# A new order of the routing block, and a token selection done tile by tile

## The chip, the cores and the metric

The kernel runs on one core of one Trainium2 chip. The metric is device time in microseconds (us) for one execution. TensorE (PE) does the matrix products, VectorE (DVE), ScalarE (ACT) and GpSimd (POOL) the rest, SyncE (SP) issues most of the transfers. Each engine works through its own list of instructions in order, and the engines meet only at semaphores. A wait therefore holds up everything that stands behind it on its engine.

## The reference

Two layers work on 2048 tokens of 512 numbers. The first is a gated linear attention and a mixture of 16 experts (two chosen per token, at most 256 tokens per expert) beside a shared expert. The second is a linear attention, and then a layer that works only on the 256 tokens with the highest router score:

```
scores = jnp.sqrt(jax.nn.softplus(logits))
_, idx = jax.lax.top_k(scores + gate_b, K)
pos = jnp.sum(onehot * (jnp.cumsum(onehot, axis=0) - 1), axis=1)
...
out = jnp.einsum('bhnd,bhde->bhne', Q, KV) * Z
x = x + out @ Wo + bo
...
scores = jnp.einsum('btd,d->bt', hidden_states, w_router)
_, idx = jax.lax.top_k(scores, k)
idx = jnp.sort(idx, axis=-1)
```

Here `hidden_states` is the layer-normalised x. Ties in the last selection go to the earlier token. The whole computation is in float32.

## The kernel before

The 2048 tokens lie as 16 tiles of 128 (one token per partition), four tiles to a block. One function after the other does one stage, each with a written list of instructions for every engine, and a barrier of all engines ends each stage. Nothing is planned by a program: the order in the code is the order on each engine.

**Routing and shared expert** (`route_and_shared`). TensorE computes the shared expert for blocks 0 to 2 (`shared_up`: the two input products g and u of three parts, `shared_down`: the output products), while VectorE finds the first choice (`choose(0)`), adds the shared output of block 0 to the rows (`add_shared`), finds the second choice, and then sets `chosen`. TensorE makes the two small prefix products ("before", L923 and L924) after four of the six input products of block 1. `give` then computes the destinations of a choice, and POOL scatters the 32 row tiles to DRAM with indirect transfers (L959). After those have landed, SyncE reads the rows of experts 0 and 1 (L768). A double barrier with a clearing of semaphores (`recycle`) follows.

**Experts** (`experts`). VectorE turns the rows of an expert (L1205), TensorE multiplies, and so on for 16 experts. The shared expert of block 3 is done at the end: part 0 (`shared_up(.., 0)`) between the output products of experts 14 and 15, parts 1 and 2 after them, then `shared_down`. Meanwhile POOL fetches expert outputs, VectorE adds them to the rows (`combine`, four tiles, two of them between the shared expert's products) and normalises block 0 for the next stage.

**Linear attention and selection** (`linear_attention`). For block n, TensorE spreads the inverses (`inverses`, L1682), VectorE multiplies them into the queries (`quotient`, L1767), and TensorE makes four output products, one per tile (L1708). They share three PSUM banks. VectorE adds each product to its rows and takes the mean and variance (`residual`, L1753 to L1758). The rest was done once per block of four tiles: POOL takes the reciprocal roots (L1598 to L1605), VectorE computes the shifts (L1775), ScalarE normalises four tiles (`norm`, L1617), VectorE takes the router scores (`score`, L1786, a product and sum of the normalised row with the router's weights), and ScalarE puts them on a diagonal (L1627), from which TensorE broadcasts them to all partitions (`spread`, L1665). The comparisons of block n follow one block later: VectorE compares each score with a row of scores and counts (L1799, L1811, L1805), ScalarE does 12 of them with a sign and a relu (L1637, L1643). TensorE sums the comparison results over partitions (`count`, L1674), with the counts of block n-2 after the output products of block n. SyncE stores the rows of a block in one transfer (L1568), after block 0 loads eight chunks of weights for the next stage (L1573), and stores base rows (x plus its normalised form) that POOL adds up (L1592) in two buffers (L1577). In the end the ranks are found and turned into 256 token numbers (L1838 to L1867).

**The layer on selected tokens** (`selected_layer`) starts with a fetch of the 256 stored rows.

Of the kernel before, what the change touches and what calls it, by code (L numbers as in the profile page):

```python
# [15 lines left out]
P = 128  # L16
T = 2048
# [752 lines left out]

def load_expert(k, sp, e, part, done):
    lo, hi = (0, W_UP) if part == "up" else (W_UP, W_ALL)
    sp.dma_start(k.w_expert[e % 2][:, lo:hi], k.io["w_expert"][e][:, lo:hi]).then_inc(done, 16)
# [23 lines left out]
def shared_up(k, pe, inner, n, m):  # L797
    up, _ = weights(k.w_shared)
    for h, what in enumerate("gu"):
        inner.free(pe, (what, n, m))  # L800
        b = k.ps[:, inner.bank((what, n, m)), :]
        up_product(pe, b, b[:, 0:BW // 2], up, k.x2nt[n], m, h, BW).then_inc(inner.filled, 1)


def shared_down(k, pe, outer, n, i, h_out, q):
# [3 lines left out]
    for m in range(FM):  # L809
        if i == 0:  # L810
# [57 lines left out]
def route_and_shared(k):  # L868
# [15 lines left out]
    for n in range(NB - 1):  # L884
        inner_n, outer_n = shared_tasks(n)
        turn_tasks += inner_n
        outer_tasks += outer_n + ([("before",)] if n == 0 else [])
    inner = Ring(k.sem, "inner", [4, 5, 6, 7], turn_tasks)
# [5 lines left out]
    with nc.Block() as block:  # L894
# [12 lines left out]
        def _(pe):  # L907
# [8 lines left out]
            for n in range(NB - 1):  # L916
                for m_ in range(FM):
                    if (n, m_) == (1, 2):

# [4 lines left out]
                        pe.matmul(b[:, E_:2 * E_], c(k, "ones"), m, start=True, stop=True).then_inc(outer.filled, 1)  # L924
                    shared_up(k, pe, inner, n, m_)
# [3 lines left out]
                for i in range(BT):  # L929
                    shared_down(k, pe, outer, n, i, s["h_out"], n * FM)  # L930

        @block.scalar
        def _(act):
# [9 lines left out]
            for n in range(NB - 1):  # L943
                for m_ in range(FM):
# [7 lines left out]
                    shared_silu(k, act, inner, n, m_, s, q)  # L952

# [12 lines left out]
        def _(dve):  # L966
# [76 lines left out]
            choose(0, first)  # L1043
            for i in range(BT):
                add_shared(0, i)
            hidden(1, 0)
            choose(1, second)
            dve.tensor_tensor(m, first, second, ALU.add).then_inc(s["chosen"], 1)
# [4 lines left out]
            hidden(1, 1)  # L1053
# [9 lines left out]
            give(0, first)  # L1063
            hidden(1, 2)
            give(1, second)
            for i in range(BT):
                add_shared(1, i)
            for n in range(2, NB - 1):
                for m_ in range(FM):
                    hidden(n, m_)  # L1070
                for i in range(BT):
                    add_shared(n, i)


def experts(k):
# [5 lines left out]
    inner_tasks, outer_tasks = shared_tasks(last_block)  # L1081
# [7 lines left out]
    with nc.Block() as block:  # L1089

        @block.sync
        def _(sp):

            sp.dma_start(k.xnt[:, 0:3 * KT * D], io["w_attention"][:, 0:3 * KT * D]).then_inc(k.attention_in, 16)
            for e in range(NE):
                if e + 2 < NE:
                    sp.wait_ge(s["xt_out"], e + 1)
# [22 lines left out]
        def _(pe):  # L1120
            def up(e):
# [3 lines left out]
                pe.wait_ge(s["xt_out"], e + 1)  # L1125
# [26 lines left out]
            shared_up(k, pe, inner, last_block, 0)  # L1152
# [5 lines left out]
            for i in range(BT):  # L1158
                shared_down(k, pe, outer, last_block, i, shared["h_out"], 0)

        @block.scalar
        def _(act):
# [32 lines left out]
            for m in range(FM):  # L1195
                shared_silu(k, act, inner, last_block, m, shared, m)

        @block.vector
        def _(dve):
            def turn(e):  # L1200
                p = e % 2
                dve.wait_ge(k.xe_in[p], 16 * quarters * (e // 2 + 1))
                if e >= 2:
                    dve.wait_ge(s["gu_full"], FM * (e - 1))
                dve.transpose(k.xet[p].rearrange("p j (b i) -> p b j i", i=SUB),  # L1205
                              k.xe[p].rearrange("p b (j d) -> p b j d", d=SUB)).then_inc(s["xt_out"], 1)

            turn(0)
            turn(1)
# [19 lines left out]
            for m in range(FM):  # L1229
                shared_hidden(k, dve, inner, last_block, m, shared, m)  # L1230
                if m:
                    for i in range(2 * (m - 1), 2 * m):
                        combine(k, dve, i)
# [257 lines left out]
def linear_attention(k):  # L1491
# [10 lines left out]
    kvo, router, junk, diagonal, base = put(KT, D), put(D), put(D), put(BT, P), put(2, D)  # L1502
# [6 lines left out]
    stats, mv, rstd, ve, shift = tiny(BT, 6), tiny(BT, 2), tiny(BT), tiny(BT), tiny(BT)  # L1509
    mean_square = tiny(BT)  # L1510
    chosen, total, place, past = tiny(NT), tiny(NT), tiny(NT), tiny(NT)
    found = tiny(ST)
    PARTS = NB + 1
    one, tied = put(1).bitcast(BF16)[:, 0:1], put(P)

    on_scalar = (0, BT, 2 * BT, 0)

    def comparisons(n):  # L1520

        return ([("act" if u < on_scalar[n] else "dve", u, n * BW, (n + 1) * BW, False) for u in range(n * BT)] +
                [("dve", u, u * P, (n + 1) * BW, True) for u in range(n * BT, (n + 1) * BT - 1)])

    def numbered(n, engine):

# [886 lines left out]
```

## Time and profile before

| what | value |
|---|---|
| time, median of 3 runs | 1142.77 us (1142.71 to 1144.14) |
| the profiled execution's own time | 1138.39 us |
| its span, first to last instruction | 1136.6 us |
| TensorE busy | 1029.5 us (91%) |
| VectorE busy | 469.6 us (41%) |
| ScalarE busy | 259.5 us (23%) |
| POOL busy | 186.9 us (16%) |
| mean granted clock of TensorE | 0.958 of 2.4 GHz |

The span is shared by all engines. A busy share is an average over stages, so it doesn't say what a change in one stage is worth. The trace is read by stage: routing ends at about 312 us of the span, the experts at 597, the sums of the linear attention at 776, the linear attention with the selection at 911, and the last layer at 1136.

### The profile page before, as it was taken

How to read it: one execution, taken by the hardware profiler on the slowest of the kernel's cores; microseconds unless marked ns; L12 is line 12 of the kernel's file. 1: busy time of each engine (PE TensorE's matmuls, PEld its weight loads, DVE VectorE, ACT ScalarE, POOL GpSimd, SP SyncE). 2: the span in 40 equal slices, each digit the busy share in tenths (PEclk: the TensorE clock that was granted, in tenths of full speed). 3: DMA queues.
4: the chain of work that ended last, by engine and by line, in shares of the span. 5: the costliest groups of instructions: out<-in, count | busy, mean ns of one | idle time of the engine just before them, and what ended most of it. 6: DMA issues, size and time to landing. Idle time of an engine off the chain costs nothing. (4 is left out here: it accounts for less than half of the span.)

```text
span 1136.6 us, 10816 instructions
## 1 busy us (share of the span) xinstructions
PE 1029.5 (91%) x3920; PEld 603.0 (53%) x3920; DVE 469.6 (41%) x974; ACT 259.5 (23%) x551; POOL 186.9 (16%) x240
## 2 busy tenths in 40 slices
PE   6799899999979999999999999998877469898998
PEld 3444444644467666677534444444323258675775
DVE  5585855556222222221053333104566935772001
ACT  2215243610001121211112111111114422452000
POOL 2212111003700000000035624310024310000000
PEclk9899999999989999999999999999989579998999
DMA  9700000302577666675233202000384534222440
GB/s 356 292 1 0 1 1 0 141 19 84 197 242 227 211 215 216 224 220 174 65 120 112 74 3 72 0 1 28 68 265 111 149 121 145 78 93 75 148 148 18
DMA packets 52997, 133.93 MB, mean 118 GB/s; under 512 B 5280, under 2 KB 21920, under 8 KB 50256
## 3 DMA queue, kind: packets, MB, share of 16 engines
q1 hardware_dynamic: 42784, 106.43, 29.7%
q0 software_dynamic: 5664, 18.35, 4.8%
q10 hardware_dynamic: 4496, 8.46, 1.9%
q8 instruction: 31, 0.51, 0.2%
q14 instruction: 22, 0.18, 0.1%
HBM read 95.20 MB, written 38.29 MB: 117 GB/s over the span
## 5 line engine op out<-in xcount | busy, mean ns | idle before, releaser
L746 PE MATMUL ps<-arena 128*128 128x256 f32 x640 | 142.5, 382 | 9.1 <-DVE arena L1205 9.1
L746 PEld LDWEIGHTS ps<-arena 128*128 128x128 f32 x640 | 122.4, 192 | 33.0 <-issue 16.8
L2105 PE MATMUL ps<-arena,xnt 128*128 128x256 f32 x448 | 102.3, 387 | 4.2 <-DVE arena L2252 2.8
L2105 PEld LDWEIGHTS ps<-arena,xnt 128*128 128x128 f32 x448 | 86.7, 195 | 19.8 <-issue 5.8
L1144 PE MATMUL ps<-arena 128*128 128x512 f32 (+1 forms) x192 | 86.7, 600 | 0.0
L1262 POOL DMA_INDIRECT arena<-expert_out,small x32 | 34.6, 1081 | 270.7 <-DMA expert_out<-arena 261.6
L1708 PE MATMUL ps<-arena 128*128 128x512 f32 x128 | 64.2, 657 | 15.1 <-DVE rows L1753 15.1
L1218 DVE TENSOR_TENSOR arena<-ps,arena 128x256 f32<-128x256 f32 x32 | 13.6, 424 | 138.4 <-ACT arena L1171 138.4
L746 PE MATMUL ps<-xnt,arena 128*128 128x512 f32 x160 | 69.7, 592 | 0.0
L463 PE MATMUL ps<-arena,xnt 128*128 128x512 f32 x128 | 58.3, 600 | 2.1 <-DVE arena L662 1.9
L455 PE MATMUL ps<-arena 128*128 128x512 f32 x128 | 57.3, 595 | 1.0 <-ACT arena L384 1.0
L1391 PE MATMUL ps<-arena,rows 128*128 128x512 f32 x128 | 57.4, 592 | 0.0
L1144 PEld LDWEIGHTS ps<-arena 128*128 128x128 f32 (+1 forms) x192 | 35.2, 189 | 41.5 <-issue 41.5
L1420 PE MATMUL ps<-xnt,arena 128*128 128x512 f32 x128 | 56.9, 592 | 0.0
L1414 PE MATMUL ps<-arena,xnt 128*128 128x512 f32 x128 | 55.6, 592 | 0.0
L1708 PEld LDWEIGHTS ps<-arena 128*128 128x128 f32 x128 | 26.1, 211 | 51.5 <-issue 30.9
L746 PEld LDWEIGHTS ps<-xnt,arena 128*128 128x128 f32 x160 | 30.3, 190 | 37.4 <-issue 37.3
L1455 DVE TENSOR_TENSOR arena<-ps,arena 128x512 f32<-128x512 f32 x16 | 11.1, 691 | 93.5 <-PE ps L1420 93.3
L812 PE MATMUL ps<-arena 128*128 128x512 f32 (+1 forms) x96 | 45.1, 620 | 4.0 <-DVE arena L854 4.0
L463 PEld LDWEIGHTS ps<-arena,xnt 128*128 128x128 f32 x128 | 23.5, 190 | 35.9 <-issue 28.9
L959 POOL DMA_INDIRECT expert_in<-rows,small x32 | 31.4, 980 | 67.9 <-DVEq L1009 58.4
L1420 PEld LDWEIGHTS ps<-xnt,arena 128*128 128x128 f32 x128 | 24.3, 190 | 30.6 <-issue 30.6
(317 smaller groups left out, 1392.1 us busy)
## 6 DMA issues: line engine op xcount, KB each, us to landing
xnt<-in_chunks_dram SPq DMA_DIRECT2D x48, 512.0 KB, 3.4
arena<-in_w_expert_dram SPq DMA_DIRECT2D x16, 1408.0 KB, 6.4
arena<-in_w_expert_dram SPq DMA_DIRECT2D x16, 768.0 KB, 5.2
rows_kept<-rows SPq DMA_DIRECT2D x4, 2052.0 KB, 12.5
expert_in<-arena SPq DMA_DIRECT2D x1, 8192.0 KB, 33.9
arena<-expert_in SPq DMA_DIRECT2D x64, 128.0 KB, 6.4
expert_out<-arena ACTq DMA_DIRECT2D x16, 512.0 KB, 6.5
out_dram<-arena SPq DMA_DIRECT2D x16, 256.0 KB, 2.0
```

What stands on the lines that cost most here:

```text
L455: mm = pe.matmul(ps[:, i, :], ot[:, i % 2, j, :], w_og[:, j, :], start=False, stop=(j == KT - 1))
L463: pe.matmul(ps[:, i, :], xnt[n % 2][:, j, i * P:(i + 1) * P], w_ig[:, j, :], start=(j == 0), stop=False)
L746: mm = pe.matmul(out, w[:, j, lo:lo + P], x[:, j, :], start=(j == 0), stop=(j == KT - 1))
L812: mm = pe.matmul(k.ps[:, outer.bank(("down", n, i)), :], k.h_shared[n % 2][0:FROWS[m], m, i * P:(i + 1) * P], down[0:FROWS[m], m, :], star ...
L959: pool.indirect_dma_start(out=k.expert_in[:, :], out_offset=bass.IndirectOffsetOnAxis(ap=k.give[slot][:, t:t + 1], axis=0), in_=rows[:, t, ...
L1144: mm = pe.matmul(ps[:, down_bank[a], :], k.he[p][0:FROWS[m], m, a * P:(a + 1) * P], w[0:FROWS[m], m, :], start=(m == 0), stop=(m == FM - 1))
L1262: pool.indirect_dma_start(out=k.taken[q % 8], out_offset=None, in_=k.expert_out[:, :], in_offset=bass.IndirectOffsetOnAxis(ap=k.take[slot] ...
L1391: mm = pe.matmul(ps[:, j, :], rows[:, t, D + j * P:D + (j + 1) * P], kt[:, t % 2, :], start=(t == 0), stop=(t == NT - 1), skip_group_check ...
L1414: mm = pe.matmul(bank(("Q", n, m)), w_q[:, j, m * P:(m + 1) * P], xnt[n % 2][:, j, :], start=(j == 0), stop=(j == KT - 1))
L1420: mm = pe.matmul(bank(("K", n, i)), xnt[n % 2][:, j, i * P:(i + 1) * P], w_k[:, j, :], start=(j == 0), stop=(j == KT - 1))
L1708: mm = pe.matmul(bank(("out", n, i)), out_t[n % 2][:, m, i * P:(i + 1) * P], kvo[:, m, :], start=(m == 0), stop=(m == KT - 1))
L2105: mm = pe.matmul(bank((what, i))[:, hh * SEL:(hh + 1) * SEL], chunk(what, i)[:, j, hh * P:(hh + 1) * P], ht[:, j, :], start=(j == 0), stop ...
```

## The change

1. Routing. Both choices come before `add_shared` of block 0, and `chosen` with them. TensorE makes the "before" products after the first input product of block 1. `give(0)` and `give(1)` move up, with `hidden(1, 0)` between them and `hidden(1, 1)`, `hidden(1, 2)` behind.
2. The first part of the shared expert's block 3 (16 products) moves from the experts to the end of routing, with its silu and product. So do the turnings of the rows of experts 0 and 1, which now stand before the barriers. At the end of the experts, all four `combine` come after the last `hidden`.
3. Selection. Statistics, reciprocal root, shift, score, normalisation, diagonal and broadcast are done per tile. The score is no longer taken from the normalised row: it is (x·w - mean·sum(w))·rstd, with x·w computed in `residual`. A score is compared with "is_ge", only against earlier tiles and its own. ScalarE compares tiles 4 to 15 with block 0. TensorE broadcasts and counts in the loop, per tile. Rows are stored per tile (16 transfers in place of 4). Some setup is added ahead of the loop (a memset, a zeroing, three small operations, and a sum over the router's weights), and the slot numbers are kept in bf16.

The core of the diff:

```
         def _(pe):
             for n in range(NB - 1):
                 for m_ in range(FM):
-                    if (n, m_) == (1, 2):
+                    if (n, m_) == (1, 0):
+                        shared_up(k, pe, inner, n, m_, "g")
                         pe.wait_ge(s["chosen"], 1)
...
+            shared_up(k, pe, inner, NB - 1, 0)
...
             choose(0, first)
+            choose(1, second)
+            dve.tensor_tensor(m, first, second, ALU.add).then_inc(s["chosen"], 1)
             for i in range(BT):
                 add_shared(0, i)
...
+            for e in range(2):
+                dve.wait_ge(k.xe_in[e], 16 * (P // SUB))
+                turn_expert(k, dve, e)
+            hidden(NB - 1, 0)
...
-            shared_up(k, pe, inner, last_block, 0)
             down(NE - 1)
...
+            for m in range(1, FM):
+                shared_hidden(k, dve, inner, last_block, m, shared, m - 1)
+            for i in range(BT):
+                combine(k, dve, i)
```

SyncE in the linear attention:

```
             for n in range(NB):
+                for i in range(BT):
+                    t = n * BT + i
+                    sp.wait_ge(s["rms_out"], n + 1)
+                    sp.wait_ge(s["norm_out"], t + 1)
+                    sp.dma_start(k.kept[t * P:(t + 1) * P, :], rows[:, t, :]).then_inc(k.rows_stored, 16)
                 if n == 0:
                     sp.wait_ge(s["kvo_out"], KT)
                     for i in range(SLOTS):
```

POOL:

```
+            for t in range(NT):
+                n, i = divmod(t, BT)
+                pool.wait_ge(s["ln_stats"], t + 1)
...
+                if i == BT - 1:
...
+                if t >= 3:
+                    base_row(t - 3)
```

ScalarE:

```
+            def compare(u):
...
+                act.activation(compared["act"][q % 4], sign[:, q % 2, :].bitcast(BF16), ACT.Relu,
+                               accum_out=lower[:, u:u + 1]).then_inc(compared_out["act"], 1)
...
+            for t in range(NT):
+                spread_diagonal(t)
+                norm(t)
+                if t > BT:
+                    compare(t - 1)
+            compare(NT - 1)
```

TensorE:

```
+            def count_lower(u):
+                q = u - BT
+                pe.wait_ge(compared_out["act"], q + 1)
...
+            def counts(u):
+                for piece in banks(u):
+                    count(piece)
+                if u >= BT:
+                    count_lower(u)
...
                     if n + 1 < NB and i % 2 == 0:
                         inverses(n + 1, i)
                         inverses(n + 1, i + 1)
+                    t = n * BT + i
+                    if t >= 2:
+                        spread(t - 2)
+                    if t >= 3:
+                        for piece in near(t - 3):
+                            count(piece)
+                    if t >= 2:
+                        counts(t - 2)
```

VectorE:

```
+                dve.bn_aggr(mv[:, t, :], stats[:, i, :]).then_inc(s["ln_stats"], 1)
+                dve.tensor_tensor_reduce(junk, x, router, 1.0, 0.0, ALU.mult, ALU.add,
+                                         dot[:, t:t + 1]).then_inc(s["dot_out"], 1)
...
+            for t in range(NT):
+                n, i = divmod(t, BT)
+                residual(n, i)
+                if n + 1 < NB and i % 2 == 0:
+                    quotient(n + 1, i)
+                    quotient(n + 1, i + 1)
+                if t:
+                    score(t - 1)
+                if t >= 2:
+                    for piece in near(t - 2):
+                        compare(piece)
+                if t:
+                    for piece in banks(t - 1):
+                        compare(piece)
```

`score(t)` is three operations on one number per partition; it waits for POOL's reciprocal root of tile t (`ln_rstd`) and gives `score_out`, for which ScalarE's diagonal waits, and `shift_out`, for which its `norm(t)` waits. `near(u)` are the comparisons of tile u with its own block, `banks(u)` those with whole blocks from block 1 on.

## Rows read from the trace of the kernel before

**Rows 1.** timeline of TensorE (start us, us, engine, line; idle before)

```profile
249.69 13.90 PE L746 MATMUL ps<-xnt,arena 128*128 128x512 f32 x32
...
320.69 1.62 PE L746 MATMUL ps<-arena 128*128 128x256 f32 x3 [9.09 <-DVE arena L1205]
...
557.34 7.03 PE L746 MATMUL ps<-xnt,arena 128*128 128x512 f32 x16
...
597.41 1.94 PE L1404 MATMUL ps<-con,rows 128*128 128x128 f32 x16 [1.20 <-PEq L1089]
```

**Rows 2.** timeline of POOL, SyncE and VectorE between routing and experts

```profile
271.38 1.23 POOL L959 DMA_INDIRECT expert_in<-rows,small  x1 [58.42 <-DVEq L1009]
...
313.81 3.79 SPq L768 DMA_DIRECT2D arena<-expert_in  x8
...
319.30 2.37 DVE L1205 STREAM_TRANSPOSE arena<-arena 128x1024 f32<-128x1024 f32 x2 [6.97 <-PEq L186]
```

**Rows 3.** timeline of VectorE at the end of the experts

```profile
579.17 1.54 DVE L1281 SCALAR_TENSOR_TENSOR rows<-arena,small,rows 128x512 f32<-128x512 f32 x2 [2.05 <-DMA arena<-expert_out,small]
...
584.74 0.86 DVE L854 TENSOR_TENSOR arena<-ps,arena 32x256 f32<-32x256 f32 x2
```

**Rows 4.** timeline of TensorE in the linear attention, its output products

```profile
788.61 5.09 PE L1708 MATMUL ps<-arena 128*128 128x512 f32 x8
...
802.82 7.13 PE L1708 MATMUL ps<-arena 128*128 128x512 f32 x16
...
870.33 5.19 PE L1708 MATMUL ps<-arena 128*128 128x512 f32 x8 [3.17 <-DVE rows L1753]
```

**Rows 5.** timeline of VectorE in the linear attention

```profile
809.61 0.16 DVE L1775 SCALAR_TENSOR_TENSOR small<-small 128x4 f32<-128x4 f32 x1 [1.42 <-POOL small L1599]
...
813.31 0.69 DVE L1786 CUSTOM_DVE_ANT_0 arena<-rows,arena 128x512 f32<-128x512 f32 x1
...
813.93 0.69 DVE L1753 TENSOR_TENSOR rows<-ps,rows 128x512 f32<-128x512 f32 x1
...
815.48 0.67 DVE L1767 TENSOR_TENSOR arena<-ps,arena 128x512 f32<-128x512 f32 x1
...
816.36 0.69 DVE L1767 TENSOR_TENSOR arena<-ps,arena 128x512 f32<-128x512 f32 x1 [0.21 <-DVE arena L1767]
...
889.48 0.75 DVE L1799 TENSOR_SCALAR_CACHE_REDUCE arena<-ps,rows 128x512 bf16<-128x512 f32 x1 [0.26 <-DVE arena L1805]
...
901.30 0.24 DVE L1838 TENSOR_REDUCE small<-small 128x16 f32<-128x80 f32 x1 [0.21 <-DVE arena L1805]
```

**Rows 6.** timeline of ScalarE in the linear attention and after it

```profile
864.24 0.40 ACT L1627 ACTIVATE arena<-con,rows 128x128 f32<-128x128 f32 x1 [1.27 <-DVE rows L1786]
...
869.53 0.69 ACT L1637 ACTIVATE arena<-ps,rows 128x512 bf16<-128x512 f32 x1 [3.12 <-DVEq L1807]
...
870.79 0.19 ACT L1643 ACTIVATION_READ_ACCUMULATOR arena<-arena 128x1 f32 x1
...
878.81 2.93 ACT L1617 ACTIVATE rows<-rows,small 128x512 f32<-128x512 f32 x4 [3.85 <-DVE small L1775]
...
911.27 1.28 ACT L2025 ACT_TABLE_LOAD   x1 [11.22 <-PEq L1558]
```

**Rows 7.** timeline of SyncE, and the landing times of the same line L1573

```profile
814.47 6.71 SPq L1573 DMA_DIRECT2D xnt<-in_chunks_dram  x8
...
DMA to landing us min/median/max: 13.3/13.9/15.7
```

**Rows 8.** the page, part 6 (KB each, median us to landing)

```profile
rows_kept<-rows SPq DMA_DIRECT2D x4, 2052.0 KB, 12.5
```

**Rows 9.** timelines of POOL and VectorE, base rows

```profile
860.68 2.96 POOL L1592 TENSOR_TENSOR arena<-rows 128x512 f32<-128x512 f32 x2
...
900.64 2.48 POOL L1592 TENSOR_TENSOR arena<-rows 128x512 f32<-128x512 f32 x2 [10.15 <-DMA out_dram<-arena]
...
860.71 1.81 DVE L1786 CUSTOM_DVE_ANT_0 arena<-rows,arena 128x512 f32<-128x512 f32 x1
```

More of the change, by code:

```diff
@@ L1063, in _ @@
             give(0, first)
+            hidden(1, 0)
+            give(1, second)
+            hidden(1, 1)
             hidden(1, 2)
-            give(1, second)
             for i in range(BT):
@@ L1080, in experts @@
     last_block = NB - 1
[L1081 removed]
+    _, outer_tasks = shared_tasks(last_block)
+    inner_tasks = [(what, last_block, m) for m in range(1, FM) for what in "gu"]
     inner = Ring(k.sem, "last_inner", [4, 5, 6], inner_tasks)
@@ L1228, in _ @@
                     turn(e + 2)
[L1229 to L1233, printed above, removed]
+            for m in range(1, FM):
+                shared_hidden(k, dve, inner, last_block, m, shared, m - 1)
+            for i in range(BT):
+                combine(k, dve, i)
             normalise(k, dve, 0)
@@ L1668, in count, with spread @@
-            def count(engine, q, u, start, end, own):
-                pe.wait_ge(compared_out[engine], q + 1)
-                which = compared[engine][q % len(compared[engine])]
-                for t in range(start // P + own, end // P):
-                    at = t * P - start
-                    mm = pe.matmul(ps[:, 4, t:t + 1], which[:, at:at + P], one, start=(u == 0 and t == 1),
-                                   stop=(u == t - 1), skip_group_check=True)
-                mm.then_inc(counted[engine], 1)
+            def spread(t):
+                pe.wait_ge(s["diagonal_out"], t + 1)
+                if t % BT:
+                    pe.wait_ge(compared_out["dve"], place_of["own", t - 1, t // BT] + 1)
+                pe.matmul(ps[:, t // BT, t % BT * P:(t % BT + 1) * P], c(k, "ones"), diagonal[:, t % BT, :], start=True,
+                          stop=True).then_inc(s["broadcast"], 1)
@@ new lines, in count @@
+            def count(piece):
+                q = place_of[piece]
+                _, u, _ = piece
+                start, end = columns(piece)
+                pe.wait_ge(compared_out["dve"], q + 1)
+                for t in range(start // P, end // P):
+                    at = t * P - start
+                    mm = pe.matmul(ps[:, 4, t:t + 1], compared["dve"][q % 8][:, at:at + P], one, start=(q == 0),
+                                   stop=(u == NT - 1), skip_group_check=True)
+                mm.then_inc(counted["dve"], 1)
@@ new lines, in _ @@
+            score(NT - 1)
+            for piece in near(NT - 2) + banks(NT - 1) + near(NT - 1):
+                compare(piece)
+            dve.wait_ge(compared_out["dve"], len(order))
+            done(dve.tensor_reduce(ahead, higher, AX.X, ALU.add))
+            dve.wait_ge(compared_out["act"], NT - BT)
+            done(dve.tensor_tensor(after, after, lower, ALU.subtract))
+            done(dve.tensor_tensor(ahead, ahead, after, ALU.add))
+            dve.wait_ge(counted["dve"], len(order))
```

317 lines of the change are left out of this document (140 added, 177 removed).

## The prediction

> **What bounds the kernel now.** I read the page's busy shares first, then for each stage the change touches the timeline of every engine, looking for what TensorE waits on. Two places leave it idle. Between routing and experts it stands for 9.09 us (the idle in brackets before 320.69) [rows 1]: POOL's scatter begins at 271.38, its 32 transfers last until 312, and only then does SyncE issue the row reads (313.81, for 3.79 us) and the barrier let VectorE turn them (319.30) [rows 2]. The linear attention with its selection lasts from 788.61, its first output product [rows 4], to 911.27, where the next stage begins [rows 6]. Two adjacent products take 7.13 us there, so one takes 3.5, and 16 would take 57 of those 123 us [rows 4]. The remainder is block-wise chains, in which TensorE waits, and a tail: VectorE finishes comparing at about 901.1 (901.30 starts the sum) [rows 5], and 10.2 us later the stage ends.
>
> **Routing.** The shared expert's 32 instructions from 249.69 (two per product) take 13.90 us, 0.43 each; "before" stood behind 32 of them and now stands behind 8 [rows 1]. `chosen` is ready by then (the second choice no longer waits behind block 1), so the destinations and the scatter come 24 x 0.43 = 10.3 us sooner: scatter from 261 to 302, rows read and landed before TensorE is done at 311.4. Nothing waits there any more. In its place TensorE runs part 0 of block 3: 16 instructions, 6.9 us as in the experts (7.03 at 557.34) [rows 1], to 318.4, then VectorE's product of it, 0.9 us, and the barriers. From SyncE's end at 317.6 to VectorE's start at 319.30 these cost 1.7 us [rows 2]. Experts start at 321.1 instead of 320.7: +0.4 us, with 6.9 us of their work done.
>
> **End of the experts.** The output product of expert 15 and all behind it come 6.9 us sooner, but the four `combine` now stand behind the last `hidden`, which ended at 585.6 (584.74 + 0.86) and will end 6.9 us sooner, at 578.7, less some 1.4 us for which it had been queued behind two of them (they begin at 579.17 and last 1.54 and 0.87 us each, the second pair over at 584.0; estimate): 577.3 [rows 3]. VectorE's work from the first combine (579.17 [rows 3]) to the end of the stage (barrier until 597.41 [rows 1]) was 18.2 us, 1.8 of it that `hidden`. The other 16.4 now follow in one piece: 593.7, a gain of 3.7 in place of 6.9. TensorE, done at 586.5, idles 7 us and restarts slowly, which costs about 1.6 us by the difference of a product after a stall (5.19) and without (3.5) [rows 4]. Sum of the first two parts: -0.4 + 3.7 - 1.6 = 1.7, say a gain of 1.8 us. Bounds: a gain of 6.5 (all work moved out pays) and a loss of 1 (barriers a microsecond longer, twice).
>
> **Setup of the selection.** The added operations before the first `quotient` are a sum over 512 columns (no such row; 0.69 for one over two inputs at 813.31 as its upper neighbour) and five tiny ones (0.16 each at 809.61, with their wait 0.2) [rows 5], 1.7 us, of which 1 us lay idle: +0.75. At the end two more tiny ones, against cheaper bf16 slots: nothing.
>
> **The loop, tile by tile.** Here the chains per block go, and if each engine simply ran its own list, the tile would cost what VectorE has to do: residual 1.55 us (813.93 to 815.48), x·w 0.70, two quotients 1.76 on six even tiles (815.48 to 816.36 is one), a score 0.4, near comparisons 0.7, whole-bank ones 0.7 each (889.48) [rows 5], about 5 us. But one wait closes a ring. TensorE's iteration t makes the output product t, then ends with `counts(t - 2)`, which from t = 6 on waits for ScalarE's comparison of tile t - 2. ScalarE has that behind `norm(t - 1)`. `norm(t - 1)` waits for `shift_out` of tile t - 1, which VectorE gives in `score(t - 1)`, and that stands behind `residual(t)`, which needs the product t just made. Product t + 1 is queued on TensorE behind the wait, and with it everything VectorE does next. So nothing of a tile lies beside the product of the next. One turn, from the end of product t:
>
> - VectorE: pick-up 0.05, residual 1.55, x·w 0.70, the first two score operations 0.21 + 0.18 [rows 5]: 2.7 us.
> - ScalarE: diagonal 0.40, norm 2.93 / 4 = 0.73, comparison 1.45 (869.53 to 870.79 + 0.19) [rows 6]: 2.6 us.
> - TensorE: count 0.2, and product t + 1. After such a gap it runs slowly at first: 5.19 us after an idle time of 3.17, 5.09 for the first of all, against 3.5 in the middle of work [rows 4]. I take 5.15.
>
> That is 10.65 us, and 12.4 on an even tile with quotients (+1.76). From product 6 to product 15 there are nine turns, three of them with quotients (t = 6, 8, 10): 3 x 12.4 + 6 x 10.65 = 101 us. Product 3 ends at 806.4 before (half of the 7.13 us from 802.82 [rows 4]), so at 807.2 with the setup. Tiles 3, 4 and 5 go at VectorE's pace of about 4.6 us: product 6 ends at 821.
>
> **The queues.** The base row of tile 2 on POOL waits for the store of tile 0, which SyncE issues only after four row stores and eight chunk loads. The chunks' issues took 6.71 us and each landed 13.3 to 15.7 us after its own [rows 7], and transfers of this queue end behind those before them: the base row at 900.64 waited 10.15 us for its store [rows 9], a row store taking 12.5 us [rows 8]. That frees POOL at about 836, and the reciprocal root of tile 6, queued behind it, comes at 837, where VectorE asks for it at 836: +0.8 us. Without the ring it would ask at 828 and lose 9. Later stores have slack in a loop this slow.
>
> **Tail.** Product 15 ends at 821 + 101 + 0.8 = 923. VectorE and ScalarE finish two more comparisons each behind one another, 9.7 us (2.7, then twice 2.6 on ScalarE, and the last near pieces), then the 10.2 us: 943. The other ending is POOL's: roots at 928, row stores landed 12.5 us later plus a late fourth, at 942, and behind them two base rows (1.3 us each, 2.96 for two at 860.68 with a collision [rows 9]) and their stores: 945. The later counts. The stage ends at 945 against 911.27: a loss of 33.7 us.
>
> By the row at 860.71 an x·w sort of operation took 1.81 us in place of 0.69 while POOL's base rows ran [rows 9]. The Trainium skill (SBUF — State Buffer, "Who interferes with whom") says that a VectorE instruction with two SBUF inputs and a GpSimd instruction that reads SBUF shut each other out for a whole instruction. The trace agrees with it. Here x·w follows the statistics before POOL can start, and only the tiny score operations of even tiles meet a base row, at most 1.27 us in three to nine turns. By that rule the time would be up to 4 to 11 us longer, by the undisturbed rows it is the sum as it stands. I keep the sum and put 4 us into the range.
>
> **Sum.** 33.7 - 1.8 = 31.9 us. The profiled execution took 1138.39 us, so it would take 1170.3. The median of the timed runs is 4.4 us above that execution, and I expect the same of the new kernel: 1142.77 + 31.9 = 1174.7, forecast 1175.
>
> **Rivals.**
> (a) The ring closes, and the clock stays at its lower level through whole products: 6.9 us each (twice 3.5) instead of 5.15, 9 x 1.75 = 15.8 us more, 1190. For it: an engine idle half of the time. Against: both restarts in rows 4 gained speed within the product.
> (b) The faster side: the ring does not bind. ScalarE's comparison would have to be done before TensorE asks, and the tiles run at 5 us with 0.5 for collisions. Then VectorE finishes its comparisons at about 885, with the 9 us stall of the queues in it, POOL's ending closes the stage at 898, 13.5 us sooner, with the 1.8 us: 1142.8 - 15.3 = 1127.5. For it: the work per engine sums to this. Against: the order of the four lists, in which I find no slack. It decides at the point where the wait in `counts` is met before the product is over.
> (c) The ring binds but TensorE keeps its full clock, 3.5 us a product: 9 x 1.65 = 14.9 us less, 1160. Against it: 3.17 us of idle time was enough for a slow restart, and the gap here is 5.5.
> (d) The changes cancel: the ring costs little and the ends gain little, 1143. I see no mechanism for just that.
>
> **How the numbers follow.** The forecast with small deviations 0.60, (a) 0.13, (c) 0.14, (b) 0.11, (d) 0.02. A difference under 0.2% (2.3 us) can't be told from none. Faster: 0.11; same: 0.02; slower: 0.87. The range from 1156 to 1193 holds the forecast's case and (a) and (c), widened by 4 us for the collisions, the gain of 6.5 us as a bound of the first parts, and leaves out (b) and (d).
>
> **What would show it.** In the changed kernel's timeline of TensorE, from product 7 on, an idle time of 5 to 6 us (7 on even tiles) before each product, ended by ScalarE's relu, and products of 5.2 us. If the gaps between products are under 1 us and VectorE is full, (b) is right. The experts should start near 321 with an idle time of 2.6 us, and the next stage near 593.7. The scatter should start near 261. The prediction falls if the output products from 7 on are 6 us apart or less.

## The result and the profile after

The changed kernel took 1180.53 us (median, 1179.69 to 1189.07) against 1142.8 (median of four executions; the 1142.77 above is that of three of them): a ratio of 1.035 with a 95% interval of 1.032 to 1.037, so 3.5% slower. Its profiled execution took 1179.69 us, with a span of 1177.9.

The page of the kernel after, busy shares, granted clock in 40 slices, and one group (busy and mean ns | idle before it):

```profile
PE 1046.4 (89%) x3936; PEld 612.4 (52%) x3936; DVE 467.6 (40%) x1017; ACT 259.8 (22%) x551; POOL 197.9 (17%) x265
...
PEclk9899999999999999999989999989677769999999
...
L1693 PE MATMUL ps<-arena 128*128 128x1 bf16 x48 | 3.2, 171 | 58.5 <-ACT arena L1651 58.5
```

L1693 is the count in `count_lower`. TensorE stands 58.5 us ahead of it, all of it ended by ScalarE's relu (L1651), and in the slices from 824.6 us on, where this waiting lies, the granted clock reads 6 to 7 tenths (8 and 9 in the two slices of the stage before them). The stage between SyncE's first load and its first load for the next stage lasts 178.2 us; it lasted 135.0 before.

Timeline of SyncE of the kernel after (start, us, engine, line), the row reads ahead of the experts and the first loads of this stage and of the next:

```profile
303.20 4.15 SPq L768 DMA_DIRECT2D arena<-expert_in  x8
...
773.74 0.33 SPq L1576 DMA_DIRECT2D arena<-in_eps_rows_dram  x1
...
951.97 0.81 SPq L1989 DMA_DIRECT2D small<-in_ln_dram  x2
```

The row reads answer to the 313.81 of [rows 2]: 10.6 us sooner. The landing times of its 16 base-row stores, from the view of that one line (L1592):

```profile
DMA to landing us min/median/max: 2.0/2.8/17.2
```

Timeline of TensorE of the kernel after (idle before, in brackets); L1733 is the output product, eight instructions each:

```profile
311.07 7.03 PE L746 MATMUL ps<-xnt,arena 128*128 128x512 f32 x16
320.52 4.76 PE L746 MATMUL ps<-arena 128*128 128x256 f32 x14 [2.42 <-PEq L186]
...
593.30 3.56 PE L1416 MATMUL ps<-con,rows 128*128 128x128 f32 x16 [7.28 <-PEq L1105]
...
816.03 3.68 PE L1733 MATMUL ps<-arena 128*128 128x512 f32 x8
826.63 0.27 PE L1693 MATMUL ps<-arena 128*128 128x1 bf16 x4 [5.37 <-ACT arena L1651]
826.76 6.35 PE L1733 MATMUL ps<-arena 128*128 128x512 f32 x8
843.58 0.27 PE L1693 MATMUL ps<-arena 128*128 128x1 bf16 x4 [10.24 <-ACT arena L1651]
843.71 6.41 PE L1733 MATMUL ps<-arena 128*128 128x512 f32 x8
...
857.17 6.51 PE L1733 MATMUL ps<-arena 128*128 128x512 f32 x8
...
868.91 5.76 PE L1733 MATMUL ps<-arena 128*128 128x512 f32 x8
...
881.73 6.18 PE L1733 MATMUL ps<-arena 128*128 128x512 f32 x8
...
893.15 5.59 PE L1733 MATMUL ps<-arena 128*128 128x512 f32 x8
...
903.97 5.30 PE L1733 MATMUL ps<-arena 128*128 128x512 f32 x8
...
914.51 5.15 PE L1733 MATMUL ps<-arena 128*128 128x512 f32 x8
...
924.76 0.27 PE L1693 MATMUL ps<-arena 128*128 128x1 bf16 x4 [4.61 <-ACT arena L1651]
924.89 5.08 PE L1733 MATMUL ps<-arena 128*128 128x512 f32 x8
```

The first two rows answer to [rows 1]: the idle time of 9.09 us ahead of the experts is 2.42, and 7.03 us of their work is done. The third is the next stage, 4.1 us sooner than in [rows 1] and 1.6 us slower in its first 16 instructions. The others are products 6 to 15. From product 1 to product 6 the timeline shows one wait of TensorE, of 0.66 us; from product 7 on each product follows a count that waits, 4.6 to 4.8 us, 5.3 to 5.4 where the turn has quotients, and 10.24 once.

One turn can be read row by row, from the end of product 14 (919.66). Timeline of VectorE of the kernel after:

```profile
919.70 0.69 DVE L1779 TENSOR_TENSOR rows<-ps,rows 128x512 f32<-128x512 f32 x1 [5.57 <-PE ps L1733]
...
922.08 0.16 DVE L1805 SCALAR_TENSOR_TENSOR rows<-arena 128x1 f32<-128x1 f32 x1
922.16 0.15 DVE L1807 SCALAR_TENSOR_TENSOR arena<-arena 128x1 f32<-128x1 f32 x1
```

Timeline of ScalarE, the same turn:

```profile
922.28 0.40 ACT L1637 ACTIVATE arena<-con,rows 128x128 f32<-128x128 f32 x1 [7.96 <-DVE rows L1805]
922.59 0.80 ACT L1630 ACTIVATE rows<-rows,arena 128x512 f32<-128x512 f32 x1
923.29 0.66 ACT L1646 ACTIVATE arena<-ps,rows 128x512 bf16<-128x512 f32 x1
923.99 0.63 ACT L1651 ACTIVATE arena<-arena 128x512 bf16<-128x512 bf16 x1
```

Residual at 919.70, score done by 922.3, diagonal, norm, and the two halves of the comparison (its sign and its relu) by 924.6; the count starts at 924.76 and product 15 at 924.89. No link of the chain has slack, and nothing else lies in it.

Timeline of POOL of the kernel after: the scatter, the queue's stall in the turn from product 7 to 8, and the last base rows:

```profile
260.75 1.23 POOL L970 DMA_INDIRECT expert_in<-rows,small  x1 [48.15 <-DVEq L1020]
...
837.65 1.26 POOL L1604 TENSOR_TENSOR arena<-rows 128x512 f32<-128x512 f32 x1 [19.33 <-DMA out_dram<-arena]
838.99 0.19 POOL L1610 TENSOR_SCALAR arena<-arena 128x1 f32<-128x1 f32 x1
839.26 0.55 POOL L1611 TENSOR_TENSOR arena<-arena,con 128x1 f32<-128x1 f32 x1
...
947.86 2.54 POOL L1604 TENSOR_TENSOR arena<-rows 128x512 f32<-128x512 f32 x2 [10.57 <-DMA out_dram<-arena]
```

Timeline of VectorE: the first combine, that stall, and its end of the stage:

```profile
577.35 1.54 DVE L1293 SCALAR_TENSOR_TENSOR rows<-arena,small,rows 128x512 f32<-128x512 f32 x2 [0.25 <-DVE arena L860]
...
839.92 1.13 DVE L1805 SCALAR_TENSOR_TENSOR rows<-arena 128x1 f32<-128x1 f32 x1 [4.42 <-POOL arena L1611]
...
936.12 1.19 DVE L1805 SCALAR_TENSOR_TENSOR rows<-arena 128x1 f32<-128x1 f32 x1
...
951.30 0.17 DVE L1899 CAST small<-small 128x2 uint32<-128x2 f32 x1
```

POOL stood 19.33 us for the store of tile 0, the root of tile 6 was queued behind its base row, and VectorE waited 4.42 us for it. At the end POOL is done at 950.4 and VectorE at 951.5, half a microsecond ahead of the next stage: VectorE's end is the later, by 1 us.

### The profile page after: what moved, and what is told of

Read it like the earlier page. It is cut to its first block and busy times, and to the rows that moved or that the text cites. A ratio compares the mean times of both kernels' runs of the same rounds, so it can differ in the third digit from the quotient of the medians.

```text
span 1177.9 us, 10991 instructions
## 1 busy us (share of the span) xinstructions
PE 1046.4 (89%) x3936; PEld 612.4 (52%) x3936; DVE 467.6 (40%) x1017; ACT 259.8 (22%) x551; POOL 197.9 (17%) x265
## 5 line engine op out<-in xcount | busy, mean ns | idle before, releaser
L746 PEld LDWEIGHTS ps<-arena 128*128 128x128 f32 x640 | 122.6, 192 | 26.1 <-issue 10.1
L1733 PE MATMUL ps<-arena 128*128 128x512 f32 x128 | 79.8, 783 | 0.0
L455 PE MATMUL ps<-arena 128*128 128x512 f32 x128 | 57.3, 596 | 1.0 <-ACT arena L384 1.0
L1693 PE MATMUL ps<-arena 128*128 128x1 bf16 x48 | 3.2, 171 | 58.5 <-ACT arena L1651 58.5
L1733 PEld LDWEIGHTS ps<-arena 128*128 128x128 f32 x128 | 31.5, 258 | 38.5 <-issue 37.2
L746 PEld LDWEIGHTS ps<-xnt,arena 128*128 128x128 f32 x160 | 30.4, 190 | 37.3 <-issue 37.3
```

Source lines behind the costliest of these rows:

```text
L455: mm = pe.matmul(ps[:, i, :], ot[:, i % 2, j, :], w_og[:, j, :], start=False, stop=(j == KT - 1))
L746: mm = pe.matmul(out, w[:, j, lo:lo + P], x[:, j, :], start=(j == 0), stop=(j == KT - 1))
L1733: mm = pe.matmul(bank(("out", n, i)), out_t[n % 2][:, m, i * P:(i + 1) * P], kvo[:, m, :], start=(m == 0), stop=(m == KT - 1))
```

## The experiments

Nine of the twelve change the kernel after. Three start from the kernel before: the routing and experts' end alone, the selection alone, and one with the chunks ahead. Executions differ by up to 5 us in the first layer already, whose code is the same in all (the shared expert's first product starts between 218.47 and 223.72), so beside each ratio to the kernel before stands the length of the stage in the profiled execution, read as above. It varies too: 135.0, 134.7 and 137.4 us for the selection as it was.

| kernel | median us | ratio, 95% | stage us |
|---|---|---|---|
| after | 1180.5 | 1.035 (1.032 to 1.037) | 178.2 |
| counts two tiles later | 1127.4 | 0.986 (0.983 to 0.990) | 124.3 |
| ScalarE compares first | 1132.1 | 0.992 (0.990 to 0.994) | 126.9 |
| TensorE kept busy in the wait | 1168.4 | 1.024 (1.020 to 1.027) | 165.0 |
| chunks behind block 0's stores | 1179.4 | 1.031 (1.027 to 1.035) | 171.3 |
| chunks ahead of all stores | 1175.1 | 1.027 (1.024 to 1.031) | 172.5 |
| routing and experts' end alone | 1141.3 | 0.999 (0.997 to 1.001) | 137.4 |
| selection alone | 1185.8 | 1.038 (1.035 to 1.040) | 179.1 |
| counts later, chunks behind | 1129.1 | 0.987 (0.985 to 0.989) | 124.4 |
| the same, combines as before | 1126.2 | 0.984 (0.982 to 0.986) | 125.0 |
| counts later, chunks ahead | 1116.8 | 0.978 (0.976 to 0.981) | 111.6 |
| the same, combines as before | 1112.6 | 0.974 (0.972 to 0.976) | 112.5 |
| before, chunks ahead | 1141.7 | 0.998 (0.996 to 1.000) | 134.7 |

**Is it the ring? Open it on TensorE.** The counts of ScalarE's comparisons are taken two tiles later; the number of instructions is the same.

```
-                if u >= BT:
-                    count_lower(u)
+                if u - 2 >= BT:
+                    count_lower(u - 2)
...
+            for u in range(NT - 2, NT):
+                count_lower(u)
```

> The changed kernel, with TensorE counting ScalarE's comparison of a tile two tiles later (iteration t counts tile t-4 instead of t-2). Ring theory (the wait for ScalarE's comparison puts VectorE, ScalarE and the next product in a row, 10.3 to 13.6 us a turn): the gaps before the products go, a tile takes 5 to 6 us, the stall behind the eight chunk loads (about 10 us) becomes the largest wait, and the time falls to 1125 to 1135 us. Rival (the work of a tile itself, or the POOL and SyncE queues, set the pace): it stays above 1165 us.

1127.4 us: 53 us less than the kernel after, and faster than before. TensorE's timeline around the one place where it still stands long between products, and its group of the count in this stage:

```profile
824.15 3.68 PE L1733 MATMUL ps<-arena 128*128 128x512 f32 x8
...
840.41 0.76 PE L1674 MATMUL ps<-arena,con 128*128 128x128 f32 x2 [11.52 <-DVE arena L1825]
...
841.17 5.72 PE L1733 MATMUL ps<-arena 128*128 128x512 f32 x8
847.13 3.68 PE L1733 MATMUL ps<-arena 128*128 128x512 f32 x8
```

```profile
L1693 PE MATMUL ps<-arena 128*128 128x1 bf16 x48 | 2.9, 164 | 0.6 <-ACT arena L1651 0.6
```

Its timelines of VectorE and of POOL, the longest wait of each in the loop:

```profile
838.46 1.13 DVE L1807 SCALAR_TENSOR_TENSOR rows<-arena 128x1 f32<-128x1 f32 x1 [12.10 <-POOL arena L1611]
```

```profile
836.18 1.26 POOL L1604 TENSOR_TENSOR arena<-rows 128x512 f32<-128x512 f32 x1 [18.69 <-DMA out_dram<-arena]
```

The 58.5 us of waiting are 0.6, and the products are 3.68 us, but for the one behind the stall. That stall, 4.42 us in the kernel after, is now 12.10: with the ring open, the queue is the next limit.

**Open it on ScalarE instead.** TensorE's list stays. ScalarE's comparison moves ahead of the next diagonal.

```
+                if t > BT:
+                    compare(t - 1)
                 spread_diagonal(t)
                 norm(t)
-                if t > BT:
-                    compare(t - 1)
```

> Kernel after with one edit on ScalarE: the comparison of tile t-1 stands ahead of the diagonal and norm of tile t instead of behind them; TensorE's list is as in the kernel after. This cuts the ring at its other place: the comparison that TensorE waits for is then behind score(t-1 of the turn before), over while the product before runs. Ring theory: the waits before the products at L1693 go to under 1 us from product 7 on, products return to 3.7 us, and the time is within 4 us of the kernel with the counts deferred, 1127.4 (so 1124 to 1132); ScalarE's comparison, now ahead of norm, delays shift and base rows by at most 1.5 us a tile, hidden. Rival: the time was lost because TensorE's own list holds counts between products, wherever ScalarE's comparison stands (the wait at the compared value moves but does not go): then 1165 or more. Second rival, a partial cut: the slow products of the first turns keep the clock low and it ends at 1140 to 1150.

```profile
L1693 PE MATMUL ps<-arena 128*128 128x1 bf16 x48 | 3.0, 166 | 4.8 <-ACT arena L1651 4.8
```

The wait of 58.5 us in this group of TensorE is 4.8 in all, and 48 us of the time are gone. So it is the closed chain that costs, not the place of the counts in TensorE's list. The waits are not all under 1 us, as was expected: the longest left at L1693 are 1.50 and 1.15. The ratio is 0.5% above that of the kernel with later counts, and the median 4.7 us, just outside what was expected; the stage is 2.6 us longer, which is no more than the stages of the old selection differ. The rest is open.

**How much of a turn is the clock?** Nine products of 256 columns into an unused part of a PSUM bank are issued ahead of each wait.

```
             def count_lower(u):
                 q = u - BT
+                if u < NT - 2:
+                    for _ in range(9):
+                        pe.matmul(ps[:, 4, 256:512], c(k, "ones"), k.qt[:, 0, 0:256], start=False,
+                                  stop=False, skip_group_check=True)
```

> The changed kernel, with nine 256-column products into unused columns of a PSUM bank added on TensorE ahead of each of ten waits for ScalarE's comparison (about 3.9 us at full clock, inside a wait of 4.6 to 5.4 us). Ring theory with the clock as one term of a turn: the products after the wait take 3.5 to 3.6 us instead of 5.1 to 6.5, the turns shrink by 1.6 to 2.9 us, nine of them, and the time falls by 15 to 22 us, to about 1162 us. Rival (the product's length lies outside the path, since VectorE is what is late): no change, 1180 us.

TensorE's timeline with the added work; the lines of the count and the product are L1697 and L1737:

```profile
844.59 0.27 PE L1697 MATMUL ps<-arena 128*128 128x1 bf16 x4 [9.18 <-ACT arena L1651]
...
904.23 0.25 PE L1697 MATMUL ps<-arena 128*128 128x1 bf16 x4 [0.74 <-ACT arena L1651]
904.35 3.68 PE L1737 MATMUL ps<-arena 128*128 128x512 f32 x8
913.14 0.25 PE L1697 MATMUL ps<-arena 128*128 128x1 bf16 x4 [0.61 <-ACT arena L1651]
```

This turn is 8.9 us in place of 10.4, its product 3.68 in place of 5.15. 12 us are gone and 41 of the ring's 53 are left: the slow products are the smaller part of the loss, the chain itself the larger. It is less than the 15 to 22 us expected. The first row shows why: in the turn with the queue's stall TensorE still waits 9.18 us, so that what product 7 saves (2.7 us) is waited out, and product 8 behind that wait still takes 6.26 us. The seven products behind it save 13.8 us together, and the stage is 13.2 us shorter.

**The queue, with the ring closed.** The eight chunk loads are issued behind the base-row stores of block 0, and in a second kernel, whose edit is shown, ahead of the first row store, behind the same wait for `kvo_out`, at about 782.

```
+            sp.wait_ge(s["kvo_out"], KT)
+            for i in range(SLOTS):
+                sp.dma_start(k.xnt[:, i * CH:(i + 1) * CH], io["chunks"][i]).then_inc(k.chunk_in[i], 16)
             for n in range(NB):
...
-                if n == 0:
-                    sp.wait_ge(s["kvo_out"], KT)
-                    for i in range(SLOTS):
-                        sp.dma_start(...)
```

> The changed kernel, with the eight chunk loads issued behind the base-row stores of block 0 instead of ahead of them. Ring theory: only the turn of tile 7 had the queue's stall in it (TensorE idle 10.24 us there instead of some 5.4), so the time falls by 4 to 6 us, to 1175 us, and all other turns stay. Rival (transfers queued ahead of the base rows hold up the whole loop through POOL): it falls by 15 us or more, below 1166 us.

> Kernel after with nothing but the eight chunk loads ahead of the first row store (ring closed, counts as they are). Theory: only the turn from product 7 to product 8 changes, whose wait is 10.24 us; it falls to the 5 us of its neighbours, 5 us less: 1174 to 1177. Rival: the queue is hidden behind the ring altogether, 1179 to 1182. If the time fell by over 10 us, the ring would not be what bounds this kernel and my reading of the kernel with counts deferred would be wrong.

Chunks behind: the wait of 10.24 us ahead of product 8 is 4.88 and the stage is 6.9 us shorter, but the median is only 1.1 us less, not told apart from that of the kernel after. Its profiled execution came to the stage 5.1 us later and left it with 3.6 us more to go, both in code that is the same: on the whole time this gain is not shown. Chunks ahead, TensorE's timeline:

```profile
827.71 0.27 PE L1692 MATMUL ps<-arena 128*128 128x1 bf16 x4 [5.37 <-ACT arena L1650]
...
839.42 0.26 PE L1692 MATMUL ps<-arena 128*128 128x1 bf16 x4 [4.88 <-ACT arena L1650]
```

The turn is 11.71 us in place of 16.95 (826.63 to 843.58), 5.2 less, the stage 5.7, the median 5.4. So in the changed kernel the stall cost 5.2 us.

**The queue, with the ring open.** Both places again, on top of the later counts.

> Kernel after with the counts of ScalarE's comparisons two tiles later, and the eight chunk loads behind the four base-row stores of block 0 instead of ahead of them. In the kernel with the counts deferred alone VectorE waited 12.1 us once for POOL's root of a tile, POOL standing 18.7 us for a store that landed behind the chunks. Theory (this stall is on the path once the ring is open): the wait goes to under 2 us, the stage ends 8 to 12 us sooner, time 1116 to 1120. Rival: another limit takes its place (the last blocks' stores and TensorE's list), 1123 to 1128, within measurement of the 1127.4 without this edit. In the kernel after with its ring closed the same edit removed some 7 us of the stage in the profile.

> Kernel after with the counts deferred by two tiles and the eight chunk loads ahead of the first row store (behind the same wait for kvo_out) instead of behind the row stores of block 0. With the chunks behind the base-row stores the stall only moved: VectorE waited 10.24 us at 858.15 in place of 12.10 at 838.46, since the base-row stores of block 1 then stood behind the chunks. Theory (any store issued within some 14 us behind the chunks lands late, and POOL's root of the next tile is queued behind the base row that waits for it): with the chunks issued at about 782, 28 us ahead of the first row store, no store meets them, the large waits of VectorE for L1611 fall to under 2 us, and the time is 1117 to 1121. Rival: the stall comes from the four row stores and four base-row stores themselves (12.5 us each to landing) and not from the chunks: it stays at 5 us or more somewhere and the time is 1123 to 1128.

Behind the stores of block 0 nothing is gained (1129.1 against 1127.4 us): the rival holds, 1 us above its range. VectorE's timeline with the chunks behind:

```profile
858.15 1.15 DVE L1807 SCALAR_TENSOR_TENSOR rows<-arena 128x1 f32<-128x1 f32 x1 [10.24 <-POOL arena L1611]
```

POOL's timeline with the chunks ahead, and the landing times of that kernel's base-row stores:

```profile
824.79 1.27 POOL L1603 TENSOR_TENSOR arena<-rows 128x512 f32<-128x512 f32 x1 [5.87 <-DMA out_dram<-arena]
...
844.47 1.31 POOL L1603 TENSOR_TENSOR arena<-rows 128x512 f32<-128x512 f32 x1 [5.81 <-DMA out_dram<-arena]
```

```profile
DMA to landing us min/median/max: 2.0/4.8/9.0
```

With the chunks behind, the stall has only moved, from 838.46 to 858.15: now the stores of block 1 stand behind the chunks. With them ahead, no store takes over 9.0 us (17.2 in the kernel after), POOL's waits are under 6.1 in the middle of the stage, VectorE nowhere waits as long as 1 us for a root, and the stage is 12.7 us shorter than with the later counts alone. The Trainium skill (DMA: Bandwidth & Descriptors, "Queues, rings and completion order") says that on each DMA engine the descriptors of one queue are consumed in the order of its ring. The landing times agree, a 256 KB store taking up to 17.2 us behind 4 MB of loads (18.9 with the later counts and the chunks behind) and 9.0 at most without them.

**The ends, and whether the parts add.**

> The kernel before with the changes of routing and of the experts' two ends alone; the selection is as before. By the forecast's sum: 1.8 us faster (by the changed kernel's trace, where the linear attention starts 2.5 us sooner, 2.5 us): 1140 to 1141 us. Rival (the moved work pays in full): 1136 us. Rival (it was nothing or a loss): 1143 us or more.

> Kernel before with only the new selection (function linear_attention of the kernel after and its wait count); routing and the end of the experts as before. Additivity: the ends alone measured -1.8 us, the stage start moved by 2.5 us in the trace, so 1180.5 + 1.8 to 2.5 = 1182 to 1183, ratio 1.034 to 1.037. Rival: the parts interact (the selection starts sooner after a busier or idler TensorE), then it differs from the kernel after by more than 4 us either way. The selection's stage by itself should last 178 us against 135 before.

The ends alone are 0.999 of the time before, the selection alone 1.038, and the whole change 1.035. The difference of the last two, 3.7 us, holds the 2.5 of the trace within its intervals. The medians lie further apart, 5.3 us (1185.8 and 1180.5), but the kernel before, timed beside each, differs by 1.1 as well. Nothing interacts that can be measured.

The gain of the ends, too small for these medians, shows in the traces once the first layer is taken out. From the shared expert's first product (219.15 before, 218.79 after) to SyncE's first load of this stage it is 557.1 us before and 554.95 after; it is 556.9 to 557.1 in the three kernels with the old ends, and 553.9 to 555.1 in the nine with the new order of both. So they gain 1.8 to 3.2 us.

Then the four `combine` back between the last two `hidden`, with chunks behind and with chunks ahead:

```
-            for m in range(1, FM):
-                shared_hidden(k, dve, inner, last_block, m, shared, m - 1)
-            for i in range(BT):
-                combine(k, dve, i)
+            shared_hidden(k, dve, inner, last_block, 1, shared, 0)
+            combine(k, dve, 0)
+            combine(k, dve, 1)
+            shared_hidden(k, dve, inner, last_block, 2, shared, 1)
+            combine(k, dve, 2)
+            combine(k, dve, 3)
```

> As the kernel with counts deferred and chunks late, and also the four combines at the end of the experts back between the last hidden products as before (the routing keeps its new order). Theory: the 7 us for which TensorE stood idle ahead of the norm's statistics and the slow restart (3.56 us for the 16 instructions in place of 1.94) go partly: 2 to 4 us less than the kernel without this edit, 1113 to 1117. Rival: the combines between only delay the last hidden product and its output, so the end of the experts moves by under 1 us and the time is the same as without it.

> The same with the four combines at the end of the experts between the last hidden products as before. On top of chunks behind the stores that edit was worth 2.9 us. Theory: the two gains add, 1114 to 1118, some 2% under the kernel before. Rival: with the queue free the end of the stage is bound by the last stores, and nothing is left of either: 1122 or more.

2.9 us and 4.2 us less. TensorE's timeline with the combines between (chunks behind):

```profile
591.58 1.94 PE L1418 MATMUL ps<-con,rows 128*128 128x128 f32 x16 [1.20 <-PEq L1105]
```

The idle time of 7.28 us and the slow restart are gone, and the next stage (L1418) begins at 591.58 in place of 592.84 without this edit: 1.3 us from the start and 1.7 from the restart (1.94 us in place of 3.64) make some 3.0 us, against 2.9 in the median. From the shared expert's first product to this stage's first load, as above, it is 550.5 and 550.1 us with the combines between, 3.4 and 4.0 less than without that edit. The last kernel, at 1112.6 us, is 2.6% faster than the kernel before.

**How much of that is the queue alone?**

> Kernel before with nothing but the eight chunk loads ahead of the first row store. It tells how much of the 2.6% of the fastest kernel belongs to the queue alone. Theory: before selects block by block, POOL's base rows waited for a store 1.50 us once in the middle (837.57) and no engine on the path stood behind it, so nothing is gained: 1141 to 1144. Rival: the chunks hold up block 0's stores and with them the norms of block 1, then 3 to 10 us less.

1141.7 us, 0.998 with an interval that touches 1: at most 0.4%, and the stage is 134.7 us in place of 135.0. Before the change, then, no engine on the path stood behind the base rows; POOL's wait in the middle of the stage is 0.81 us with this edit and 1.50 without it. The fastest kernel's gain needs the selection tile by tile, with its ring open.

## Why the prediction was right, and where it was off

The direction, the mechanism and the range held. Forecast 1175, measured 1180.5. Between profiled executions the difference is larger: 1170.3 was summed and 1179.69 measured. 9.4 us were missed, and part of it was given back because the median of the new kernel lies 0.8 us above its profiled execution, not the 4.4 taken over from the kernel before. 8.8 of the 9.4 lie in the end of this stage (951.97 for 943.2, which is 945 less the 1.8 gained), 0.6 in the last layer (225.9 us for 225.3).

**Routing.** Right: scatter at 260.75 for 261, experts at 320.52 for 321.1, idle 2.42 for 2.6. (The 311.4 at which TensorE was said to be done before is 311.6: 320.69 less 9.09.)

**End of the experts.** Combines from 577.35 for 577.3, next stage at 593.30 for 593.7, idle 7.28 for 7, restart 1.6 for 1.6. The first parts gained 2.5 us (776.23 to 773.74) for 1.8, or 2.1 without what the first layer differs by. That the new order of the combines was the worse choice stood in the sum (7 us of idle time) but was not drawn out of it: undone, it gave 2.9 and 4.2 us.

**Start of the selection.** Product 6 ends at 819.71, 822.2 without the 2.5 us gained ahead of it; the forecast was 821.

**The ring.** The wait is where it was put, ended by the relu that was named, and taking it away took the loss with it, by either of two edits. Its idle times are shorter than forecast, 4.6 to 4.8 us for 5 to 6 and 5.3 to 5.4 for 7: part of the gap between two products is TensorE's own small work, on a turn with quotients the inverses of 1.13 us too. The nine turns last from 819.71 to 929.97, 110.3 us for 101.9 with the stall. Three terms:

- The product, taken as 5.15 us throughout. The nine rows sum to 52.3 us, so 5.8 each: 6.0 us missed. This is the step that failed by size: I took one restart [rows 4] for all of them, but seven of the nine took longer. The trace of the kernel before had two longer restarts, which the rows leave out, 16 instructions in 8.83 us after a wait of 3.66 and in 9.22 after one of 8.26; with half of 7.13 for the second product of each, the first took 5.3 and 5.7:

```profile
841.83 9.22 PE L1708 MATMUL ps<-arena 128*128 128x512 f32 x16 [8.26 <-DVE rows L1753]
```

- The queue's stall, taken as 0.8, cost 5.2. POOL's base row began at 837.65, not 836; and between it and the diagonal lie its own 1.26 us, two operations for the root (0.19 and 0.55) and a score operation of 1.13 us beside the next base row. I had let the root follow 1 us behind the store and the score cost nothing. That opening the ring would make it a stall of 9 us was in the text; it was 12.1.
- All else in a turn: 5.23 us for 5.5 (919.66 to 924.89), and 7.05 for 7.26 on an even tile (850.12 to 857.17). In sum 2.1 us less.

6.0 + 4.4 - 2.1 is 8.3 us, and by so much the turns were forecast too short.

**Tail.** 22.0 us from the end of product 15, as forecast. But its two ends were 945 for POOL and 943 for VectorE, and VectorE's came last, by 1 us: there, two score operations beside POOL's base rows took 1.25 and 1.19 us in place of 0.2. POOL's end came 20.4 us after product 15, not 22, and VectorE's 21.5, not 20. That the length fits is partly luck.

**The port rule.** By the Trainium skill (SBUF — State Buffer, "Who interferes with whom"), a VectorE instruction with two SBUF inputs contends with a GpSimd instruction that reads SBUF; the forecast drew from it up to 4 to 11 us more. The trace agrees with it in kind: single-number operations of VectorE with two SBUF inputs took 1.13 to 1.25 us beside a base row. In the kernel after three such fell on the path, some 3 us, of which one is in the stall and two in the tail.

**Rivals.** (a) named the right direction: the clock was low through most of three products (6.35 to 6.51 us, 6.9 forecast; the granted clock was 0.56 to 0.57 of the full one in them, where the lower level is 0.5) and less in the others, down to 5.08 us at 0.72; its full price was not reached. (c) is excluded: products of 3.68 us came back only with the wait filled or gone. (b) and (d) need the ring open, and what (b) describes was built (its 13.5 us are 13.3 by its own rows, 911.27 less 898): 1127.5 was forecast for it and 1127.4 measured with the later counts, with the stall of the queue in both, which is partly luck, as the stall was 12 us and not 9.

## What to carry to other kernels

When a loop is pipelined over engines by hand, write down for each wait what its releaser stands behind, and follow that back: if it comes to the product just made, one iteration's whole chain becomes serial, however idle every engine is. Here VectorE was busy for 86 of the stage's 178 us, ScalarE for 36. Moving the consumer by a tile or two, or the producer by one place, costs no instruction and was worth 53 and 48 us here. Then look at what is queued on the DMA queue ahead of a store that frees a buffer: bulk loads go where no such store follows within their landing time, not merely behind the first one.

## What the runs showed of the chip

- The duration of a product behind a gap was not one number. By the gap ahead of it: 6.41 us after 10.24, 6.51 after 5.42, 5.08 after 4.61, against 3.68 after 0.74. The same eight instructions cost up to 1.8 times as much. The gap alone doesn't give the duration: behind 4.83 us a product took 5.76 in the kernel after and 5.38 with the chunks behind the stores. What decides between them is not shown.
- More of the work than of the waiting fell into the low clock. In the kernel after the granted clock was 0.91 while TensorE waited ahead of product 9 (851.7 to 857.05) and 0.56 while it ran (857.17 to 863.68), 0.95 in the wait ahead of product 15 and 0.72 while that ran; only in the long wait of 10.24 us was it low too, 0.61. With the wait filled it was 1.00 in both (899.36 to 904.23, and 904.35 to 908). So a mean over a stage says little of what its products cost.
- A single restart of 5.19 us after 3.17 us of idle time [rows 4] was no guide to the repeated ones.
- A two-input operation of VectorE on 128 x 1 numbers took 1.13 to 1.25 us beside POOL's base row, 0.16 to 0.22 otherwise.
- A 256 KB store landed in 2.0 to 9.0 us with only the row stores (513 KB each) and other base rows queued ahead of it, and in up to 17.2 and 18.9 behind eight loads of 512 KB.
